# Local attention: the queries' inverse norms move from the queries into the scale of the exponentials

**Trace summary.** The page is one execution under the profiler, slowest core; times in us unless marked ns, Lnnn a source line. Parts: engine busy times, 40 slices in busy tenths (PEclk is TensorE's granted clock), DMA queues, the critical chain, the costliest instruction groups (busy, mean ns, idle before and its releaser), DMA issues.

```text
span 362.9 us, 8585 instructions; the slowest of 8 cores (359.2 to 362.9 us)
## 1 busy us (share of the span) xinstructions
PE 330.1 (91%) x3025; PEld 245.0 (68%) x3025; DVE 263.8 (73%) x672; ACT 238.3 (66%) x631; POOL 202.5 (56%) x237
## 2 busy tenths in 40 slices
PE   8898899998999989998778899999988889999993
PEld 4586576666776755755555677888866557878892
DVE  6586267665785476888999998635799999853354
ACT  3206254664867887797786887896464887878552
POOL 5413362552556334446959997933659789773220
PEclk9989999999999999999999999999999999999998
DMA  5710101011002800020001201030001010021001
GB/s 124 188 57 30 61 26 65 2 54 40 0 3 53 260 20 3 0 87 0 3 1 31 60 3 31 18 84 2 0 3 43 2 46 3 2 46 45 3 15 45
DMA packets 13891, 14.12 MB, mean 39 GB/s; under 512 B 3486, under 2 KB 11544, under 8 KB 13848
## 3 DMA queue, kind: packets, MB, share of 16 engines
q1 hardware_dynamic: 13848, 13.56, 13.8%
HBM read 7.46 MB, written 0.52 MB: 22 GB/s over the span
## 4 chain that ended last, share of the span: by engine, by line
PE 57%; DVE 14%; issue 8%; SPq 8%; POOL 6%; ACT 4%; DMA 2%; DVEq 0%; POOLq 0%; ACTq 0%
SPq L267 6%; PE bank L2057 5%; PE bank L1991 4%; PE bank L2006 4%; PE bank L1869 4%; PE bank L126 4%; PE bank L1967 3%; PE bank L187 3%; PE bank L1950 3%; PE bank L2068 3%; PE bank L1920 2%; DMA a_q_apart<-a_qk_halves 2%; PE bank L520 2%; DVE l_ss L2181 2%; DVE l_rb L2176 2%
## 5 line engine op out<-in xcount | busy, mean ns | idle before, releaser
L1869 PE MATMUL bank<-l_wsplit,l_hsplit 128*128 128x512 f32 x144 | 43.2, 418 | 5.2 <-ACT l_v L2426 1.9
L841 POOL TENSOR_SCALAR_AFFINE_SELECT a_probs<-a_probs 128x512 f32<-128x512 f32 x48 | 29.6, 634 | 32.1 <-ACT a_probs L927 32.0
L2436 ACT ACTIVATE l_probs<-bank,l_negm 128x128 f32<-128x128 f32 x128 | 45.1, 380 | 3.3 <-DVE l_negm L2213 3.2
L2326 POOL TENSOR_TENSOR l_qk<-l_ra,l_rb 128x512 f32<-128x512 f32 x32 | 41.4, 1297 | 8.7 <-DVE l_rb L2176 8.4
L753 DVE TENSOR_REDUCE a_negm<-bank 128x2 fp32r<-128x512 f32 (+1 forms) x48 | 32.1, 687 | 17.4 <-PE bank L475 10.5
L2341 POOL TENSOR_TENSOR l_probs<-l_probs,l_rec 128x512 f32<-128x512 f32 x32 | 33.0, 1040 | 14.7 <-DVE l_rec L2220 14.6
L2334 POOL TENSOR_TENSOR l_qk<-l_qk,l_rn 128x512 f32<-128x512 f32 x32 | 32.9, 1042 | 8.3 <-DVE l_rn L2197 8.2
L120 ACT ACT_TABLE_LOAD x27 | 34.6, 1283 | 1.3 <-PEq L2605 0.8
L927 ACT ACTIVATE a_probs<-bank 128x512 f32<-128x512 f32 x48 | 26.8, 588 | 11.9 <-PE bank L520 11.7
L126 PE MATMUL bank<-still 128*128 128x512 bf16 x111 | 32.9, 401 | 1.3 <-DVE still L779 1.3
L1869 PEld LDWEIGHTS bank<-l_wsplit,l_hsplit 128*128 128x128 f32 x144 | 24.3, 189 | 11.3 <-issue 5.9
(11 more groups left out here) (273 smaller groups left out, 865.3 us busy)
## 6 DMA issues: line engine op xcount, KB each, us to landing
l_ve<-l_v SPq DMA_DIRECT2D x8, 256.0 KB, 3.1
l_wqkv<-in_wqkv SPq DMA_DIRECT2D x2, 768.0 KB, 4.9
a_k_dense<-a_qk_halves SPq DMA_DIRECT2D x9, 128.0 KB
a_q_apart<-a_qk_halves SPq DMA_DIRECT2D x36, 32.0 KB
l_ve<-l_v SPq DMA_DIRECT2D x8, 128.0 KB, 3.2
l_w<-in_w SPq DMA_DIRECT2D x2, 341.0 KB, 4.9
x_tok<-in_x SPq DMA_DIRECT2D x4, 128.0 KB, 3.1
a_rope<-in_rope SPq DMA_DIRECT2D x8, 64.0 KB, 2.5
```

The source lines that it names most:

```text
L841: nc.gpsimd.affine_select(heads, heads, [[0, QUAD], [later, P]], ALU.is_ge, 0.0, base=0, channel_multiplier=-later).then_inc(s_keep, 1)
L1869: last = nc.tensor.matmul(bank[:, :], x[:, p, hh, t * P:(t + 1) * P], wsplit[:, wh, m, :], start=n == 0, stop=n == SPLIT - 1)
L2326: nc.gpsimd.tensor_tensor(qk[:, p, c, :, :], ra[:, c % 2, :, :], rb[:, c % 2, :, :], ALU.add).then_inc(s_sum, 1)
L2436: last = nc.scalar.activation(probs[:, c, k, :], sbank[c % 2][:, k * P:(k + 1) * P], ACT.Exp, bias=negm[:, p, c, k:k + 1], accum_out=rsum[ ...
```

**Timings so far.**

- time, median of 3 runs: 364.04 us (362.15 to 367.05)
- profiled execution: 364.59 us, span of its slowest core 362.9 us
- PE busy: 330.1 us (91%)
- DVE busy: 263.8 us (73%)
- ACT busy: 238.3 us (66%)
- POOL busy: 202.5 us (56%)
- POOL, multiplications by inverse norms, L2334: 32, 32.9 us
- POOL, sums of the rotary terms, L2326: 32, 41.4 us
- ACT, exponentials of the local part, L2436: 128, 45.1 us, mean 380 ns
- DVE, negated maxima, L2213: 32, 21.2 us

**Reference program.**

```python
def l2norm(t):
    return t / jnp.clip(jnp.linalg.norm(t, axis=-1, keepdims=True), 1e-12)

def _layer(x, wqkv, qs, ksc, wo, lg, lb, w1, b1, w2, b2):
    h = shift_token(x)
    q, k, v = jnp.split(h @ wqkv, 3, axis=-1)          # 8 heads of 64
    ...
    q = l2norm(q) * qs
    k = l2norm(k) * ksc
    q, k = rotary_xpos(q, k)
    o = local_attention(q, k, v)     # softmax(8 q k^T + mask) v, windows of 64 and the one before
    x = x + o @ wo
    ...
```

**Modification.** Queries are no longer multiplied by their inverse norms: `unit` is called for the key chunks only, and the transposition of a query chunk waits for the rotary sum instead. The scores are then too large by the query's norm. The inverse norms of the queries become the per-row scale of the exponentials, read from memory, and POOL multiplies the negated maxima (4 numbers a row) by them in a new stage `scale_maxima`, for which ACT waits instead of for DVE. The tables of turns of all engines in all parts are made anew, with other places for PE's `stay_warm` matmuls among them; of these only POOL's for the local part is shown.

```diff
+    shift = sb("shift", [P, 2, CH, PAIRS])
...
         def qk_t(c):
             def stage(i, p):
-                since(pe, s_kn, i, CH, c + 1)
+                if c % 2:
+                    since(pe, s_kn, i, QK, c // 2 + 1)
+                else:
+                    since(pe, s_sum, i, CH, c + 1)
...
         def inverse_norms(i, p):
 
             since(dve, s_guess, i)
-            since(dve, s_kn, i - 2, CH)
+            since(dve, s_kn, i - 2, QK)
+            since(dve, s_exp, i - 2, CH)
...
         def maxima(c):
             def stage(i, p):
                 since(dve, s_S, i, CH, c + 1)
-                since(dve, s_exp, i - 2, CH, c + 1)
+                since(dve, s_shift, i - 2, CH, c + 1)
...
+        def scale_maxima(c):
+            def stage(i, p):
+                since(pool, s_negm, i, CH, c + 1)
+                since(pool, s_rn, i)
+                since(pool, s_exp, i - 2, CH, c + 1)
+                norms = rn[:, p, c // 2 * 2, :].rearrange("p (k w) -> p k w", w=2)[:, :, c % 2]
+                nc.gpsimd.tensor_tensor(shift[:, p, c, :], negm[:, p, c, :], norms, ALU.mult).then_inc(s_shift, 1)
+            return stage
+
...
-            (split, 0, (96, 104, 117, 129, 164, 165, 177, 187,)),
-            (add_terms(0), 0, (102, 111, 121, 135, 166, 171, 185, 196,)),
-            (add_terms(1), 0, (103, 115, 128, 138, 168, 176, 186, 201,)),
-            (add_terms(2), 0, (106, 116, 131, 146, 169, 178, 189, 203,)),
-            (add_terms(3), 0, (110, 119, 132, 149, 170, 179, 191, 210,)),
-            (unit(0), 0, (108, 122, 133, 144, 172, 180, 192, 204,)),
-            (unit(1), 0, (109, 124, 134, 145, 173, 181, 195, 206,)),
-            (unit(2), 0, (112, 125, 139, 147, 174, 182, 197, 208,)),
-            (unit(3), 0, (114, 126, 140, 152, 175, 188, 198, 212,)),
...
+            (split, 0, (96, 104, 118, 129, 172, 173, 183, 196,)),
+            (add_terms(0), 0, (102, 110, 122, 139, 175, 181, 193, 205,)),
+            (add_terms(1), 0, (103, 113, 127, 141, 176, 182, 194, 209,)),
+            (add_terms(2), 0, (106, 117, 133, 144, 177, 184, 198, 215,)),
+            (add_terms(3), 0, (109, 120, 134, 149, 179, 186, 200, 223,)),
+            (unit(1), 0, (108, 123, 135, 150, 178, 188, 202, 216,)),
+            (unit(3), 0, (112, 125, 146, 152, 180, 191, 203, 224,)),
+            (scale_maxima(0), 0, (114, 130, 143, 157, 185, 199, 212, 222,)),
+            (scale_maxima(1), 0, (115, 131, 145, 158, 187, 201, 213, 225,)),
+            (scale_maxima(2), 0, (121, 136, 151, 162, 192, 206, 217, 230,)),
+            (scale_maxima(3), 0, (126, 137, 153, 163, 195, 208, 218, 231,)),
...
         def exps(c):
             def stage(i, p):
                 table(g, "exp")
-                since(act, s_negm, i, CH, c + 1)
+                since(act, s_shift, i, CH, c + 1)
                 since(act, s_pt, i - 1, CH, c + 1)
                 since(act, s_rec, i - 2, CH, c + 1)
                 for k in range(PAIRS):
                     last = nc.scalar.activation(probs[:, c, k, :], sbank[c % 2][:, k * P:(k + 1) * P], ACT.Exp,
-                                                bias=negm[:, p, c, k:k + 1],
+                                                bias=shift[:, p, c, k:k + 1],
+                                                scale=rn[:, p, c // 2 * 2, 2 * k + c % 2:2 * k + c % 2 + 1],
                                                 accum_out=rsum[:, p, c, k:k + 1])
                 last.then_inc(s_exp, 1)
             return stage
```

More of the change, by code:

```diff
@@ L618, in tensor @@
[L618 to L621, removed]
+            (first_modulations, 0, (21,)),
+            (xT, 0, (23, 36, 71, 128,)),
+            (proj_q, 0, (26, 38, 74, 130,)),
+            (out_bias, 0, (54,)),
+            (proj_k, 0, (30, 45, 80, 135,)),
+            (pick_keys(0), 0, (39,)),
+            (pick_queries(0), 0, (40,)),
@@ new lines, in tensor @@
+            (pick_keys(1), 0, (41,)),
+            (pick_queries(1), 0, (42,)),
+            (proj_v, 0, (32, 55, 85, 161,)),
+            (scores(0), 0, (48, 100, 139, 197,)),
+            (scores(1), 0, (49, 103, 143, 198,)),
+            (scores(2), 0, (52, 104, 144, 201,)),
+            (scores(3), 0, (56, 107, 147, 203,)),
+            (scores(4), 0, (59, 111, 152, 208,)),
+            (neg_t(0), 0, (60, 108, 155, 206,)),
+            (scores(5), 0, (61, 114, 153, 210,)),
+            (neg_t(1), 0, (63, 120, 162, 219,)),
@@ new lines, in tensor @@
+            (scores(6), 0, (62, 116, 156, 212,)),
+            (scores(7), 0, (66, 118, 163, 215,)),
+            (scores_t(0), 0, (70, 119, 160, 220,)),
+            (scores(8), 0, (72, 121, 165, 221,)),
+            (scores_t(1), 0, (75, 125, 164, 225,)),
+            (scores(9), 0, (73, 123, 167, 226,)),
+            (scores_t(2), 0, (79, 126, 169, 228,)),
+            (scores_t(3), 0, (83, 138, 170, 234,)),
+            (neg_t(2), 0, (76, 131, 175, 235,)),
+            (scores(10), 0, (77, 132, 174, 230,)),
@@ new lines, in tensor @@
+            (scores_t(4), 0, (86, 140, 176, 236,)),
+            (scores(11), 0, (78, 133, 185, 231,)),
+            (scores_t(5), 0, (88, 142, 179, 240,)),
+            (values(0), 0, (84, 134, 178, 243,)),
+            (scores_t(6), 0, (101, 145, 199, 245,)),
+            (back(0), 0, (89, 137, 184, 246,)),
+            (values(1), 0, (94, 148, 193, 256,)),
+            (neg_t(3), 0, (90, 141, 190, 250,)),
+            (scores_t(7), 0, (102, 146, 202, 251,)),
+            (back(1), 0, (99, 151, 196, 260,)),
@@ L622, in tensor @@
+            (scores_t(8), 0, (105, 149, 205, 254,)),
+            (values(2), 0, (113, 157, 211, 264,)),
+            (scores_t(9), 0, (106, 150, 207, 259,)),
+            (scores_t(10), 0, (109, 154, 213, 261,)),
+            (back(2), 0, (115, 159, 217, 267,)),
+            (scores_t(11), 0, (110, 158, 216, 265,)),
+            (values(3), 0, (124, 166, 223, 270,)),
+            (back(3), 0, (129, 172, 229, 272,)),
             (modulations, 0, (44,)),
-            (out_t, 0, (168, 181, 232, 274,)),
@@ new lines, in tensor @@
+            (proj_o, 0, (173, 192, 237, 277,)),
+            (y_t, 0, (177, 194, 241, 280,)),
+            (stay_warm, 0, (0, 1, 2, 3, 4, 5, 6, 7, 8, 9, 10, 11, 12, 13, 14, 15, 16, 17, 18, 19, 20, 22, 24, 25, 27, 28, 29, 31, 33, 34, 35, 37, 43, 46, 47, 50, 51, 53, 57, 58, 64, 65, 67, 68, 69, 81, 82, 87, 91, 92, 93, 95, 96, 97, 98, 112, 117, 122, 127, 168, 180, 181, 182, 187, 188, 191, 204, 247, 248, 253, 286, 287, 288, 289, 292, 295, 303, 307, 309, 311, 312, 316, 317, 321, 322, 323, 325, 326, 327, 328, 331, 332, 338, 340, 344, 345, 347, 348, 352, 353, 354, 355, 356, 357, 358, 359, 360, 361, 362, 363, 364,)),
@@ L782, in vector @@
             (ones_columns, 0, (0,)),
-            (own_heads, 0, (9,)),
+            (own_heads, 0, (10,)),
             (queries(0), 0, (13,)),
@@ L789, in vector @@
             (first_modulations, 0, (4,)),
-            (measure, 0, (1, 5, 10, 15,)),
-            (normalise, 0, (3, 7, 31, 46,)),
+            (measure, 0, (1, 5, 9, 12,)),
+            (normalise, 0, (3, 7, 27, 37,)),
             (out_bias, 0, (22,)),
[L793 to L798, removed]
@@ L810, in vector @@
[L810 to L815, removed]
+            (rotate(0), 0, (6, 11, 31, 51,)),
+            (rotate(1), 0, (8, 17, 32, 53,)),
+            (masks, 0, (15,)),
+            (maxima(0), 0, (18, 38, 56, 83,)),
+            (maxima(1), 0, (19, 39, 57, 84,)),
+            (maxima(2), 0, (21, 40, 58, 85,)),
@@ new lines, in vector @@
+            (maxima(3), 0, (23, 41, 59, 88,)),
+            (maxima(4), 0, (24, 42, 62, 89,)),
+            (maxima(5), 0, (25, 43, 63, 90,)),
+            (maxima(6), 0, (26, 45, 64, 94,)),
+            (maxima(7), 0, (28, 46, 66, 95,)),
+            (maxima(8), 0, (29, 48, 67, 98,)),
+            (maxima(9), 0, (30, 50, 70, 99,)),
+            (maxima(10), 0, (33, 52, 71, 104,)),
+            (maxima(11), 0, (34, 55, 76, 105,)),
+            (divide(0), 0, (35, 54, 77, 112,)),
+            (divide(1), 0, (36, 61, 82, 117,)),
@@ L816, in vector @@
+            (divide(2), 0, (44, 65, 93, 122,)),
+            (divide(3), 0, (49, 69, 102, 124,)),
+            (modulations, 0, (47,)),
+            (gated_bias, 0, (68,)),
+            (add, 0, (72, 80, 108, 129,)),
+            (stats, 0, (73, 81, 109, 131,)),
         )
@@ L858, in gpsimd @@
             (clear, 1, (0,)),
[L859 to L870, removed]
+            (inverse_root, 0, (1, 2, 7, 8,)),
+            (add_terms, 0, (3, 5, 15, 30,)),
+            (low_half, 0, (4, 6, 18, 34,)),
+            (blocked(0), 0, (9, 23, 37, 54,)),
+            (blocked(1), 0, (10, 24, 38, 56,)),
+            (blocked(2), 0, (11, 25, 39, 57,)),
+            (blocked(3), 0, (12, 26, 40, 61,)),
+            (blocked(4), 0, (13, 27, 42, 62,)),
+            (blocked(5), 0, (14, 28, 43, 63,)),
+            (blocked(6), 0, (16, 29, 45, 64,)),
+            (blocked(7), 0, (17, 31, 46, 66,)),
```

(260 more changed lines are left out.)

135 lines of the change are left out of this document (1 added, 134 removed).

**Forecast.** The prediction took DVE, POOL and PE to bound the kernel in turns where the change acts. From 364.0 us it subtracted 3 for POOL's relief and added 1 for costs: 362 us, 8 in 10 between 358 and 367.

**Effect.** Change in run time: +1.6%.

| | before | after |
|---|---|---|
| time, median | 363.27 us (4 runs) | 369.43 us (4 runs) |
| ratio, 95% interval | | 1.0162 (1.0123 to 1.0202) |
| profiled spans of the cores | 359.2 to 362.9 us | 365.0 to 367.2 us |
| PE busy | 330.1 us | 333.0 us |
| DVE busy | 263.8 us | 262.6 us |

The kernel is slower by 1.6%, some 6 us. The ratio is estimated from the single runs and is not the quotient of the medians. Some executions show a die with a lower granted clock and a longer time; all medians here leave these slow runs out. POOL did become lighter, by 9.4 us; ACT became heavier by 10.9 us.

A forecast was written before the change was run, and what follows sets the result against it.

The forecast's parts named there:

- The step that failed: Local exponentials on ACT: scale read from memory adds at most 0.07 us on each of 128, 9 us, mostly in idle time.
- the hop: Score tiles going from DVE through POOL to ACT: 0.2 us and two handovers later; 1 us counted together with longer exponentials.
- The gain: Lighter POOL where the layers fill: 2 us gained at the first layer, about 1 at the second.
- The small product on POOL: 32 added products of 128x4 on POOL, estimated at 0.2 us each, 6.4 us in all.
- POOL's net relief: Multiplications removed (16.7 us) against products added (6.4 us): POOL left with some 10 us less.
- The rival told beforehand: At most of 32 score tiles exponentials wait for POOL's turn, 0.3 us each, holding PE: about 370 us; no chance given.

**Why the prediction was wrong.**

The forecast was 362 us, a gain of some 2 us from the 364.04 known then, in a range of 358 to 367; the kernel took 369.43 against 363.27.

**The main cause** is the scale operand of the exponentials. A per-row scale read from memory makes each of 128 exponentials 87 ns longer (380 to 467 ns). Put alone into the kernel before, as a column of ones, it took the time from 363.65 to 370.07 us; with it replaced by a constant, the kernel after took 361.16 us. From the ratios to the kernel before, 1.0162 for the whole change and 0.9933 without the operand, it costs the changed kernel 2.3%, about 8 us; the rest of the change gains about 2.5.

**The step that failed** was the sentence that the longer exponentials cost ACT up to 9 us, "mostly in idle time", with 1 us counted for them and the way of the maxima through POOL (the hop) together. Their size was somewhat low: at most 0.07 us each was expected, 0.087 was measured, 11.7 us in all on core 0 (45.0 to 56.7 with the column of ones). Their place was wrong. ACT's busy share of 77 to 85% in those stretches on core 0 is an average; in the kernel before, at 223.5 us on core 0, ACT stands idle until DVE's maxima arrive, then runs eight exponentials in a row, and only then has PE the two score banks back. Scores, maxima, exponentials and bank are a closed loop, and here the idle time of ACT lies ahead of its turn, where it can't absorb longer exponentials. PE, 20.00 of 20 us busy from 210 to 230 us before, had arrived at the banks just in time (0.2 us of waits); in the changed kernel, with eight exponentials some 0.7 us longer for a tile of 128 tokens, it waited 5.9 us, and without the scale operand 0.2 again. With only the first or only the second of a unit's two tiles lengthened, the kernel before lost 4.8 or 4.0 us: there is no single place to mend, the exponentials of both tiles count.

The Trainium skill, in "ScalarE: Activation LUTs", section "What ACT_TABLE_LOAD costs", says that each per-partition operand read through a pointer adds about 93 ns to an activation. The trace agrees: 87 ns in the mean duration, some 93 ns from start to start (2.76 to 3.50 us for eight). On 128 exponentials that rule would give an estimated 12 us of ACT, against 11.7 measured.

**The gain agrees in size, but its cause is not separated.** Half of POOL's multiplications went, 16.7 us of it, and 3 us were forecast for that: 2 where the first layer fills and 1 where the second does. Without the scale operand the change is 2.5 us faster than before (361.16 against 363.65 us), new tables included. On core 0 PE then did 0.8 us more work from 190 to 210 us and 1.0 more from 270 to 290, where the layers fill. The runs do not separate the relief of POOL from the tables, so the agreement may be partly luck.

**The small product on POOL** was estimated at 0.2 us and took 0.25, 8.0 us for 32 instead of 6.4. POOL's net relief of 9.4 us is close to the 10 forecast.

**The rival told beforehand** came nearest in time, with 370 us and longer exponentials as one part of it, but its main part was the wrong one. It had most of the 32 groups of exponentials, four each, wait for POOL's turn to scale the maxima, at 0.3 us a group. With the exponentials released by DVE directly the kernel still took 368.42 us, at most some 1.4 us better with overlapping intervals, and with the scale operand gone as well the hop made no difference (361.16 with it, 361.23 without). That it came near in time is luck.

**What stays open:** the two halves of the loss add up to 8.8 us where the whole is 6.4, and on the mean of all cores to 7.7 where the whole is 6.5; these runs can't say whether that is scatter or slack in the loop that the first lengthening uses up. And that the loss travels through the two score banks is read from the waits and not shown by a run, such as one with more banks. On core 0 PE's waits for the banks account for 5.7 of the 9.1 us between the change without and with the operand, and for 4.7 of the 6.9 us in the kernel before. In the latter PE also waited 1.1 us, after none, to transpose probabilities, since reciprocals and POOL's multiplications come later behind longer exponentials; in the changed kernel this second way is only 0.3 us.

**What to carry to other kernels.**

Before moving a factor into an activation's scale, ask whether the activation had a scale operand already: an operand read from memory is paid on every instruction, and on short ones (128 elements) it is a quarter of their length. Weigh it by where the instruction stands, not by its engine's busy share: instructions that begin at once after a producer and hold a buffer that the busiest engine wants next can pass much of their growth on: 6.4 of 11.7 us here, though the engine was busy only 77 to 85% of the time in these stretches. Here 16 multiplications were saved on POOL, which stood on the path only while a layer fills, at the price of 128 longer instructions in a loop that PE depends on.

**What the runs showed of the hardware.**

- A scale operand of one value a partition lengthened an exponential of 128x128 out of a bank by 87 ns, from 380. A column of ones and real inverse norms both gave 467 ns, and a constant in the instruction 379. A column of zeros as bias and a changing one, both with the scale operand, differ little, 472 against 467.
- The read of the accumulated sum behind each exponential kept its length, 219 ns before and 216 with the ones, and the spacing of exponentials grew by some 93 ns, the operand's whole price.
- POOL's multiplication of 128x4 took 249 ns, next to 1044 for 128x512.
